# Down product of the expert layer one pipeline step later, in two pieces among the first scores; gate and up products in one piece; inner row masks later

### What does this kernel compute?

```python
x = x + attn(layernorm(x))        # 16 heads of 8 channels
#   attn: softmax((q k^T + q . pos_emb[clip(r - l, -64, 8)]) / sqrt(8)) @ v @ Wo.T + bo
x = x + ffn(layernorm(x))         # 8 experts, inner width 64, top 1
#   ffn: logits = x @ gate_w.T; sel = argmax; rw = sigmoid(max)
#   for e: xs = x * (rw * (sel == e)); g = xs @ w_gate[e].T; u = xs @ w_up[e].T
#          out += (u * silu(g)) @ w_down[e].T
```

### Which lines change?

The down product of a batch moves from step b+2 to step b+3, into the bank PO, in two halves: one after score chunk 0, one after max chunk 5. The second gate/up product moves ahead of the q/k projection, and DVE masks its rows ahead of the two output turns. On ScalarE the q/k copies follow the gates' scale and tanh, and the result's copy (now of batch i-3) stands ahead of the copy of the turned rows. On DVE the first maximum follows the hidden gate and product, and the two inner masks (HM) come two and three maxima later. X2 gets a third buffer. The last such down product falls into the tail.

```diff
         def down_bank(bt, t):
-            return (MX[0], BC)[t] if ends(bt) else MX[1] if bt.b == NB - 2 else BB
+            return (MX[0], BC)[t] if ends(bt) else MX[1] if bt.b == NB - 2 else BB if bt.b == NB - 3 else PO
...
             # PE, pv
                     pe.wait_ge(s_exp, bt.count(NCH, NCH))
+                    if (due := bt.by(-3).count(1, 1)) is not None:
+                        pe.wait_ge(s_yc, due)
...
             # PE, step_all
                 pv(m1, 1)
                 gate_up(m2, 0)
+                gate_up(m2, 1)
                 project_qk(i2)
-                gate_up(m2, 1)
                 max_chunk(i1, 0)
                 max_chunk(i1, 1)
                 score_chunk(i0, 0)
+                down_half(m3, 0)
                 score_chunk(i0, 1)
                 max_chunk(i1, 2)
                 project_out(m1)
...
                 score_chunk(i0, 4)
                 max_chunk(i1, 5)
+                down_half(m3, 1)
                 score_chunk(i0, 5)
...
                 score_chunk(i0, 8)
-                down_half(m2, 0)
                 max_chunk(i1, 9)
-                down_half(m2, 1)
                 x2_turn(m1)
                 score_chunk(i0, 9)
...
             # PE, tail
             score_chunk(xl, 2)
+            down_half(xc, 0)
             project_out(xp)
+            down_half(xc, 1)
...
             # ScalarE, step_all
                 hidden_masks(m2)
-                qk(i2)
                 gates_scale(m2)
                 gate_tanh(m2)
+                qk(i2)
                 exps(i0, 0)
...
                 exps(i0, 8)
+                result(m3)
                 turned_x2(m1)
-                result(m2)
                 exps(i0, 9)
...
             # DVE, step_all
                 rows_mask(m2, 0)
+                rows_mask(m2, 1)
                 out_turn(m1, 0)
                 out_turn(m1, 1)
-                rows_mask(m2, 1)
                 out_norm(m1)
                 out_scale(m1)
                 out_back(m1)
-                maxima(i1, 0)
                 hidden_gate(m2)
                 hidden_product(m2)
+                maxima(i1, 0)
                 maxima(i1, 1)
...
                 maxima(i1, 5)
+                maxima(i1, 6)
+                maxima(i1, 7)
                 hidden_mask_first(m2)
-                maxima(i1, 6)
-                hidden_mask_second(m2)
-                maxima(i1, 7)
                 maxima(i1, 8)
                 maxima(i1, 9)
+                hidden_mask_second(m2)
                 maxima(i1, 10)
```

More of the change, by code:

```diff
@@ L171, in build @@
         XBB = sb("XBB", [P, NT, D], F32)
-        X2 = [sb(f"X2{p}", [P, NT, D], F32) for p in range(2)]
+        X2 = [sb(f"X2{p}", [P, NT, D], F32) for p in range(3)]
         ST2 = sb("ST2", [P, NT, 6], F32)
@@ L307, in run @@
                 step_all(i // 2, i % 2)
-        xd, xp, xl = [Batch(0, NB - k) for k in (3, 2, 1)]
+        xc, xd, xp, xl = [Batch(0, NB - k) for k in (4, 3, 2, 1)]
         def ends(bt):
@@ L471, in step_all @@
                 load_m(cur, (2, 3))
-                late = Batch(trip, u - 3)
+                late = Batch(trip, u - 4)
                 if late.there():
@@ L516, in _ @@
             load_m(xl, (2, 3))
-            store(Batch(0, NB - 4))
+            store(Batch(0, NB - 5))
+            store(xc)
             store(xd)
@@ L812, in down_half @@
                     pe.wait_ge(s_hm, bt.count(2, 2))
+                    pe.wait_ge(s_ot, bt.by(2).count(2, 1))
                 last = down_tile(bt, t)
@@ L860, in logits @@
                 elif (due := bt.by(-1).count(1, 1)) is not None and not ends(bt):
-                    pe.wait_ge(s_yc, due)
+                    pe.wait_ge(s_ht, due)
                 for t in range(NT):
@@ L913, in step_all @@
             def step_all(trip, u):
-                i2, i1, i0, m1, m2 = [Batch(trip, u + k) for k in (2, 1, 0, -1, -2)]
+                i2, i1, i0, m1, m2, m3 = [Batch(trip, u + k) for k in (2, 1, 0, -1, -2, -3)]
                 score_chunk(m1, 14)
@@ L1260, in norm2 @@
                 for t in range(NT):
-                    copy(X2F[:, t, :], X2[bt.par][:, t, :], ACT.Identity, scale=RS2[:, t, :],
+                    copy(X2F[:, t, :], X2[bt.b % 3][:, t, :], ACT.Identity, scale=RS2[:, t, :],
                          bias=NM2[:, t, :]).then_inc(s_x2f, 1)
@@ L1330, in result @@
                     act.wait_ge(s_y[prev.par], due)
-                copy(Y[bt.par][:, :, :], BB[:, 0:NT * D].rearrange("p (t d) -> p t d", t=NT),
+                copy(Y[bt.par][:, :, :], PO[:, 0:NT * D].rearrange("p (t d) -> p t d", t=NT),
                      ACT.Copy).then_inc(s_yc, 1)
@@ L1367, in step_all @@
             def step_all(trip, u):
-                i3, i2, i1, i0, m1, m2 = [Batch(trip, u + k) for k in (3, 2, 1, 0, -1, -2)]
+                i3, i2, i1, i0, m1, m2, m3 = [Batch(trip, u + k) for k in (3, 2, 1, 0, -1, -2, -3)]
                 exps(m1, 14)
@@ L1463, in _ @@
                 exps(xl, n)
+            result(xc)
             hidden_high(xd)
@@ L1584, in norm2 @@
                 apart(dve, bt)
-                normalise(bt, X2[bt.par], MV2, RS2, X2F, s_x2f)
+                normalise(bt, X2[bt.b % 3], MV2, RS2, X2F, s_x2f)
             def gates_scale(bt):
@@ L1646, in result_last @@
                     dve.wait_ge(s_y[xl.par], xl.by(-2).half(16, 16))
-                v.tensor_tensor(Y[xl.par][:, t, :], down_bank(xl, t)[:, D * t:D * t + D], X2[xl.par][:, t, :],
+                v.tensor_tensor(Y[xl.par][:, t, :], down_bank(xl, t)[:, D * t:D * t + D], X2[xl.b % 3][:, t, :],
                                 ALU.add).then_inc(s_yf, 1)
@@ L1793, in attended @@
                 dve.wait_ge(s_xbb, bt.count(1, 1))
-                if (due := bt.by(-2).count(1, 1)) is not None:
+                if (due := bt.by(-3).count(1, 1)) is not None:
                     dve.wait_ge(s_yf, due)
-                v.tensor_tensor(X2[bt.par][:, :, :], wo_bank(bt)[:, 0:NT * D].rearrange("p (t d) -> p t d", t=NT),
+                v.tensor_tensor(X2[bt.b % 3][:, :, :], wo_bank(bt)[:, 0:NT * D].rearrange("p (t d) -> p t d", t=NT),
                                 XBB[:, :, :], ALU.add).then_inc(s_x2, 1)
@@ L1805, in ln2_stats @@
                 for t in range(NT):
-                    v.bn_stats(ST2[:, t, :], X2[bt.par][:, t, :]).then_inc(s_ln2, 1)
+                    v.bn_stats(ST2[:, t, :], X2[bt.b % 3][:, t, :]).then_inc(s_ln2, 1)
             def ln2_aggregate(bt):
@@ L1826, in result @@
                 v.tensor_tensor(Y[bt.par][:, :, :], down_bank(bt, 0)[:, 0:NT * D].rearrange("p (t d) -> p t d", t=NT),
-                                X2[bt.par][:, :, :], ALU.add).then_inc(s_yf, 1)
+                                X2[bt.b % 3][:, :, :], ALU.add).then_inc(s_yf, 1)
             def logits_max(bt):
@@ L1998, in _ @@
             maxima(x2, 6)
+            maxima(x2, 7)
             norm2(x0)
-            maxima(x2, 7)
             maxima(x2, 8)
@@ L2155, in result @@
                 apart(pool, bt)
-                g.tensor_tensor(Y[bt.par][:, :, :], Y[bt.par][:, :, :], X2[bt.par][:, :, :],
+                g.tensor_tensor(Y[bt.par][:, :, :], Y[bt.par][:, :, :], X2[bt.b % 3][:, :, :],
                                 ALU.add).then_inc(s_yf, 1)
```

### Where does the old version spend its time?

The page is one execution under the profiler, slowest core; times in us unless marked ns, Lnnn a source line. Parts: engine busy times, 40 slices in busy tenths (PEclk is TensorE's granted clock), DMA queues, the critical chain, the costliest instruction groups (busy, mean ns, idle before and its releaser), DMA issues.

```text
span 436.1 us, 18770 instructions
## 1 busy us (share of the span) xinstructions
PE 403.1 (92%) x7827; PEld 352.3 (81%) x7827; DVE 353.8 (81%) x901; ACT 293.7 (67%) x607; POOL 184.5 (42%) x320
## 2 busy tenths in 40 slices
PE   8898887999999999999999999999999999999846
PEld 3797677898989888888989898888889898888625
DVE  4888467788898897888898997978888888878775
ACT  7555647686878778686868786886868686657221
POOL 4669425171726455361717254452717161411010
PEclk9999899999999999999999999999999999999998
DMA  8411847758492929376594929284675739000000
GB/s 252 133 27 40 235 62 232 114 178 167 142 203 76 233 58 259 70 221 127 164 182 137 206 70 239 55 250 85 209 126 188 147 130 207 12 4 14 8 8 26
DMA packets 84277, 57.77 MB, mean 132 GB/s; under 512 B 7776, under 2 KB 76256, under 8 KB 84064
## 3 DMA queue, kind: packets, MB, share of 16 engines
q1 hardware_dynamic: 82848, 56.51, 51.4%
q10 hardware_dynamic: 1344, 0.06, 0.3%
HBM read 31.31 MB, written 24.77 MB: 129 GB/s over the span
## 4 chain that ended last, share of the span: by engine, by line
PE 55%; DVE 24%; ACT 10%; issue 8%; POOL 2%; DMA 1%; DVEq 0%; ACTq 0%; POOLq 0%
DVE MXR L1742 12%; PE PO L700 7%; PE MX L560 6%; PE BC L700 6%; PE MX L566 5%; PE SC L560 5%; ACT PT L1118 5%; PE BA L538 4%; PE BA L540 3%; PE BA L539 3%; PE SC L566 3%; ACT XNF L1250 2%; DVE HM L1775 2%; PE BB L538 1%; DVE ST L1806 1%
## 5 line engine op out<-in xcount | busy, mean ns | idle before, releaser
L1742 DVE TRANSPOSE_TENSOR_REDUCE MXR<-MX 128x16 f32<-128x512 f32 x256 | 176.8, 704 | 44.9 <-PE MX L566 42.2
L1118 ACT ACTIVATE PT<-SC 128x512 f32<-128x512 f32 x248 | 140.1, 597 | 36.7 <-PE SC L566 31.3
L560 PE MATMUL MX<-Z,K 128*128 128x128 f16 (+1 forms) x1056 | 102.7, 217 | 11.3 <-DVE MXR L1742 7.6
L560 PE MATMUL SC<-Z,K 128*128 128x128 f16 x992 | 95.9, 216 | 2.5 <-ACT PT L1118 1.3
L560 PEld LDWEIGHTS MX<-Z,K 128*128 128x128 f16 x1056 | 64.6, 97 | 20.7 <-DVE MXR L1742 17.0
L566 PE MATMUL MX<-R,TZ 128*128 128x64 f16 x1354 | 69.5, 192 | 0.0
L560 PEld LDWEIGHTS SC<-Z,K 128*128 128x128 f16 x992 | 62.7, 97 | 5.5 <-ACT PT L1118 5.4
L566 PE MATMUL SC<-R,TZ 128*128 128x64 f16 x1270 | 65.1, 192 | 0.0
L2090 POOL TENSOR_SCALAR OC<-OC 128x256 f16<-128x256 f32 x14 | 5.7, 404 | 124.2 <-DVE OC L1725 124.2
L566 PEld LDWEIGHTS MX<-R,TZ 128*128 128x128 f16 x1354 | 56.6, 97 | 0.0
L566 PEld LDWEIGHTS SC<-R,TZ 128*128 128x128 f16 x1270 | 53.1, 97 | 0.0
(11 more groups left out here) (288 smaller groups left out, 869.5 us busy)
## 6 DMA issues: line engine op xcount, KB each, us to landing
turned_q<-QA SPq DMA_DIRECT2D x28, 512.0 KB, 4.3
R<-turned_q SPq DMA_DIRECT2D x56, 256.0 KB, 5.6
K<-wide_k SPq DMA_DIRECT2D x14, 384.0 KB, 6.6
flat_q<-QK SPq DMA_DIRECT2D x28, 128.0 KB, 2.0
Z<-flat_q SPq DMA_DIRECT2D x56, 64.0 KB, 3.6
wide_k<-QK SPq DMA_DIRECT2D x14, 192.0 KB, 2.0
XF<-in_x SPq DMA_DIRECT2D x16, 128.0 KB, 4.2
XB<-in_x SPq DMA_DIRECT2D x16, 128.0 KB, 3.7
```

The source lines that it names most:

```text
L560: last = mm(o[:, :, split:QR], keys_of, moving[:, :, split:QR], start=g == 0 and not split, stop=g == NG - 1 and not groups, skip_group_ch ...
L1118: copy(PT[:, rt, :, QR * lb:QR * lb + QR], score_bank(bt, n)[:, :].rearrange("p (h l) -> p h l", h=NH), ACT.Exp, scale=SCALE).then_inc(s_e ...
L1742: v.tensor_reduce(MXR[:, rt, :].rearrange("p (j g b) -> p g j b", j=4, b=8)[:, :, :, lb], MX[n % 2][:, :].rearrange("p (h l) -> p h l", l= ...
```

### How fast was the old version?

| | |
|---|---|
| time, median of 3 runs | 438.04 us (436.5 to 438.79) |
| profiled execution | 438.03 us, span 436.1 us |
| PE busy | 403.1 us (92%), 7827 matmuls |
| DVE busy | 353.8 us (81%) |
| ScalarE (ACT) busy | 293.7 us (67%) |
| GpSimd (POOL) busy | 184.5 us (42%) |
| granted TensorE clock | 0.992 |

### Faster or slower?

The edit cost 2.4% of the run time.

The changed kernel takes 448.15 us, median of 4 runs (446.76 to 449.05), against 437.5 us before (436.5 to 438.79, 4 runs): ratio 1.0239, 95% interval 1.0198 to 1.028. Its profiled execution took 446.76 us with a span of 445.0 us.

The account below looks back on a forecast made before the run. PE was taken to bound the steps; 0.7 us more in each of 12 steps (8.4 us), about 1 us less in the first, and 1.3 us plus a result copy in the tail gave 446.5 us, between 435.5 and 450.

Parts of the forecast that it names:

- PE bounds the steps, and the change would save its short waits for the maxima and the masked rows: PE's only large waits: 6.1 us over seven steps for DVE's maxima, 1.7 us for masked rows; the change aims at both.
- The down product ahead of score chunk 5 delays exponential 5, the query copies, X2F and X2N, and PE then waits at the turn of the normalised rows: Both halves, 1.3 us, precede chunk 5; X2F and X2N come 0.8 to 0.9 us later, PE waits almost 2 us.
- X2F was taken to follow ScalarE's list alone: On ScalarE, exponential 5, two query copies and exponential 6 precede X2F at 236.47; exponential 5's delay passes on to X2F.
- Behind the turn little changes; the result's copy may return 0.1 us: After PE's turn of the normalised rows: little change; the result's copy off ScalarE's way may return 0.1 us.
- The lost waits at the head of the step are a gain of 0.3 to 0.4 us: Ahead of score chunk 5: lost waits return about 0.3 to 0.4 us of the 1.3 us for both halves.
- The sum: Whole kernel: 0.7 us over 12 steps is 8.4; first step about 1 less; tail gains 1.3 plus a result copy.

### Why was the prediction nearly right, and where it missed?

The forecast was 446.5 us and slower; measured were 448.15 us, against 437.5 before. The main cause, as measured: the down product, moved ahead of score chunk 5, makes exponential 5 and all that ScalarE does behind it later, so the normalised rows (ScalarE scales them as X2F, GpSimd splits them as X2N) reach PE 0.65 us later in each step; PE has no down product left to fill that time and waits 1.32 us for them, where it had no wait before. A second, smaller cause is that DVE's two inner masks now run beside small GpSimd operations of the first normalisation and lengthen them. Each step of the pipeline became 0.87 us longer (24.05 to 24.92). With the down product and the inner masks put back to their old places and the head of the step undone, but the product still one step later, the step was 23.85 us and the kernel took 437.19 us, where the kernel before took 439.56 on the same chip.

- **PE bounds the steps, and the change would save its short waits for the maxima and the masked rows.** Right: over seven steps they fell from 7.8 to 3.4 us (weight loads).
- **The down product ahead of score chunk 5 delays exponential 5, the query copies, X2F and X2N, and PE then waits at the turn of the normalised rows.** Right as a mechanism, and the larger part. The turn came 0.65 us later (16.51 to 17.17), against a forecast of 0.8 to 0.9, and PE waited 1.3 us there, not almost 2. With the second half of the product put back in front of the turn (and both masks behind maximum 9), the turn came at 16.62 us; with ScalarE's X2F taken ahead of one query copy and PE's list untouched, it came 0.47 us earlier than in the changed kernel and the kernel took 444.53 us (ratio 1.0129 to the kernel before, where the changed kernel had 1.0239).
- **X2F was taken to follow ScalarE's list alone.** That reading missed about 0.4 us of slack. Exponential 5 started 1.1 us later in the step (12.93 instead of 11.80), more than forecast, but X2F only 0.7 us later (15.04 instead of 14.33), because in the kernel before X2F did not come as soon as ScalarE's list allowed: it started 0.04 us behind the last of GpSimd's four small operations of the second normalisation. These operations had been lengthened by the two inner masks beside them; in the changed kernel they are done 1.0 us before X2F starts (lines below).
- **Behind the turn little changes; the result's copy may return 0.1 us.** This is the step that failed. The part behind the turn grew by 0.23 us, which is two effects. The inner masks, which the forecast left out of its sum, had been moved beside the four small GpSimd operations that the first normalisation waits for; with the masks alone put back, the part behind the turn fell by 0.43 us and the kernel took 445.2 us (ratio 1.0134). The result's copy returned 0.2 us rather than 0.1, by the timeline, without a run of its own: in the kernel with product, masks and head put back, the part behind the turn was 7.32 us against 7.53 before.
- **The lost waits at the head of the step are a gain of 0.3 to 0.4 us.** Only within the changed kernel. With the head alone undone the step was 24.83 us, so the new head cost 0.09 us net. With product and masks back, undoing the head took the step from 24.27 to 23.85 us: it costs 0.42 us once nothing hides it. The first maximum now waits behind the hidden gate and product, PE waits 0.73 us for that maximum, and DVE works without a pause from the hidden gate to PE's last wait ahead of the turn. Part of the 0.42 us may be one more collision: the hidden product took 0.65 us instead of 0.29 beside GpSimd's cutting of the attention output OC into high and low halves. No run took that collision away.
- **The sum.** The forecast added 0.7 us for each of twelve steps, took off 1 us for the first and added 1.3 us and a result copy in the tail. On 438.04 us that is 446.7 us before the copy, so 446.5 is a little less than its own terms. In the profiled pair ten steps grew by 0.87 us and the last two by 0.84 and 0.21; the first, which has no down product, did not shrink but grew by 0.28, since PE waited 1.2 us for X2N there too. Together that is 10.1 us where 7.4 were forecast. Past the last scaling of the maxima the kernel took 0.9 us more, less than forecast; in the other seven kernels with the later product it took 1.5 to 3.0 us more than before, in one trace each, so the size of that term stays open. In the profiled pair the stretch ahead of the loop hid 2.2 us of the loss. The number came within 1.7 us partly by luck, since the terms missed in both directions.

The single effects depend on one another, since they overlap in the same stretch. On the way from the changed kernel to the one with all three put back they are 0.43 (masks), 0.22 (product, with the new head) and 0.42 us (head), together 1.07, and it ends 0.2 us below the kernel before, for which the result's copy is the likely reason. With the old head, moving product and masks back takes 0.98 us, from 24.83 to 23.85. Of that 0.55 us lie ahead of the turn (17.08 to 16.53) and 0.43 behind it, which is what the masks alone were worth with the new head; that leaves 0.55 for the product. How much the masks are worth under the old head was not run, so this split is an estimate.

The collision of the masks is seen in one step of the changed kernel. Its timeline, GpSimd and then DVE:

```profile
266.59 0.67 POOL L2109 TENSOR_SCALAR VE<-MV 128x2 f32<-128x2 f32 x1
267.32 0.22 POOL L2110 TENSOR_SCALAR VE<-MV 128x2 f32<-128x2 f32 x1
...
268.41 0.20 POOL L2114 TENSOR_TENSOR NM<-VE,RS 128x2 f32<-128x2 f32 x1
```

```profile
266.13 1.04 DVE L1782 TENSOR_TENSOR HM<-HT,MH 128x1024 f16<-128x1024 f16 x1
```

The mask starts while GpSimd is in its subtraction for X2N (265.95 to 266.62) and takes 1.04 us instead of 0.65; GpSimd's next operation starts inside the mask and takes 0.67 us instead of 0.23, ending 0.1 us behind it. Without the collision the four operations take 1.6 us from first start to last end, here 2.0. The Trainium skill, "SBUF — State Buffer", section "Who interferes with whom", says that a DVE instruction with two SBUF inputs contends with a GpSimd instruction that reads SBUF. The trace agrees: both of the mask's inputs are in SBUF, and each engine stood still for about 0.4 us in turn.

In the kernel before, the masks stood beside the last two small operations of the second normalisation, which ScalarE's X2F waits for. GpSimd and then DVE:

```profile
234.75 0.99 POOL L2119 TENSOR_TENSOR RS<-VE,HALF 128x2 f32<-128x2 f32 x1
235.82 0.61 POOL L2121 TENSOR_TENSOR NM<-VE,RS 128x2 f32<-128x2 f32 x1
```

```profile
234.52 0.65 DVE L1775 TENSOR_TENSOR HM<-HT,MH 128x1024 f16<-128x1024 f16 x1
235.73 0.64 DVE L1775 TENSOR_TENSOR HM<-HT,MH 128x1024 f16<-128x1024 f16 x1
```

The last of them ended at 236.43 and X2F started at 236.47. In the changed kernel the same two operations took 0.71 and 0.20 us. So the change did not bring the collision of the masks with GpSimd into the kernel; it moved it from the second normalisation, for whose rows PE did not wait, to the first, for which ScalarE waits (0.39 us ahead of XNF, its scaling of those rows, in the changed kernel).

### What carries over to other kernels?

A product that fills a gap in front of a late arrival costs little there; moved to where it relieves one engine, it delays whatever its own engine owes to the others behind it. So follow the lists of the other engines from the first instruction behind the new place to the wait at the old one, and ask at each instruction on that path which engine really held it: here X2F was held by GpSimd and not by ScalarE, which hid 0.4 us of the delay. An instruction that is off the path can still lengthen the path if it slows another engine beside it, as DVE's masks took GpSimd's small operations from 0.2 to 0.7 us, so each move on DVE is checked against GpSimd's timeline. And when a part of a change is undone, give the instructions that depended on it their old neighbours too: in both runs that put half or all of the product back and left the masks behind maximum 9, the masks still ran beside GpSimd, and the steps stayed at 24.69 and 24.78 us.

### What did the runs show of the hardware that was not expected?

- DVE and GpSimd lengthen each other. GpSimd's 128x2 scaling took 0.22 to 0.23 us alone and 0.53 to 0.77 beside a mask, its 128x2 power 0.71 alone and 1.0 beside one; DVE's mask took 0.65 alone and 1.04 where it started inside GpSimd's subtraction for X2N, but in the kernel before, where each mask started ahead of the GpSimd operation (0.99 and 0.61 us), it kept its 0.65. DVE's HF (128x128 from two SBUF tiles) took 0.29 us with GpSimd idle and 0.65 beside the cutting of OC, in all eleven such steps of the changed kernel's loop.
- The granted clock ahead of the loop differs between executions at nearly the same work. In the kernel before it was 0.57 in the stretch from 52 to 56 us, so mostly at the lower of its two levels (1.2 of 2.4 GHz), in the changed kernel 1.00, and the 32 matmuls of the first attention output took 3.45 and 1.93 us. These are the windows of the two kernels, before and then changed (length, busy time and instructions of PE, PEld, DVE, ACT and POOL, granted clock, DMA share, GB/s):

```profile
52.00:56.00 4.00, 4.00 (x48) 2.53 (x47) 0.63 (x1) 0.00 (x0) 0.00 (x0) 0.57 1.25 210
```

```profile
52.00:56.00 4.00, 3.94 (x70) 2.54 (x62) 1.16 (x2) 0.00 (x0) 0.00 (x0) 1.00 1.13 166
```

PE had been busy for 2.47 us of the 4 us ahead of it in both kernels. In the trace with half of the product put back the clock was 0.50 from 60 to 64 us and 0.75 from 64 to 68, and the loop began at 80.97 us instead of 75.4 to 77.1 in the other seven traces of a changed kernel. So a difference of 2 us between two single traces can lie here, and lengths of steps are the safer comparison.
